# Expert stage: first rows fetched one stage earlier, weight requests on another queue, left-over weight splitting moved ahead of each expert's tiles

### What does this kernel compute?

```python
x = x + L0_attn(layernorm(x)) + L0_ffn(layernorm(x))
xn = layernorm(x)
x = x + L1_attn(xn) + L1_ffn(xn)

def L1_ffn(x, Wg, bg, W1, b1, W2, b2):        # 4096 tokens, D = 256, FF = 1024, E = 8
    gate = softmax(xt @ Wg + bg)
    _, idx = top_k(gate, 2)                    # each token goes to two experts
    sel = one_hot(idx, E).sum(axis=1) > 0
    for e in range(E):
        y = relu(xt @ W1[e] + b1[e]) @ W2[e] + b2[e]
        out = out + sel[:, e:e + 1] * y
```

### What does the change do?

The rows of expert 0's first tile are fetched at the end of `stage_b` into a buffer of their own (with one more block of padding behind expert 0, which now takes two tiles at least). In `stage_c` all requests for weights 1, 2 and 3 and for `b1` are ScalarE's. GpSimd frees `y` at the end of a tile, and `y` starts free. GpSimd splits the pieces left for an expert's successor ahead of the tiles and not behind them, and ScalarE's cast of piece 3 waits for that.

```diff
@@ stage_b @@
+                def first_rows():
+                    sp.wait_ge(w_lo_done, len(names))
+                    sp.wait_ge(padded, 16 * (NE + 2))
+                    for i in range(RM):
+                        sp.wait_ge(sent[i], 32 * NT * ((B - 1 - i) // RM + 1))
+                    sp.dma_start(dispatch.rows, rows[0:TILE, :].rearrange("(t p) d -> p t d", p=P)).then_inc(rows_in, 16)
...
                         if b == B:
                             store(b - 2)
+                            first_rows()
...
@@ stage_c @@
             def _(sp):
-                sp.dma_start(b1_c[:], b1).then_inc(b1_in, 16)
                 sp.sem_inc(x_free, 1)
                 for e in range(NE):
-                    if e + 3 < NE:
+                    if e >= 1 and e + 3 < NE:
                         wait_split(sp, e)
                         load_weights(sp, e + 3)
-                    with sp.Fori(0, tiles_of(sp, e)) as i:
+                    with sp.Fori(0 if e else 1, tiles_of(sp, e)) as i:
                         load(row_of(e, i))
...
             def _(pe):
-                transposes()
+                transposes(dispatch.rows)
...
             def _(act):
                 def cast(e, i, k):
                     w, at = piece(e, i, k)
+                    if k == PIECES // 2 - 1:
+                        act.wait_ge(late_done, e - 2)
                     nc.scalar.copy(w_hi[w][:, at], raw[w][:, at]).then_inc(cast_done[k], 1)
-                x_high()
+                act.dma_start(b1_c[:], b1).then_inc(b1_in, 16)
+                x_high(False)
                 load_weights(nc.scalar, 1)
                 act.dma_start(b2_row[:], b2).then_inc(b2_in, 16)
                 load_weights(nc.scalar, 2)
+                load_weights(nc.scalar, 3)
...
             def _(dve):
                 x_low()
+                dve.sem_inc(y_free, 1)
...
             def _(pool):
-                pool.sem_inc(y_sent, 16 * TB)
...
                 for e in range(NE):
+                    if by_engines(e):
+                        wait_raw(pool, e + 2)
+                        with pool.Fori(pool.value_load(late[0:1, e:e + 1], min_val=0, max_val=PIECES // 2 - 1), PIECES // 2) as i:
+                            split_high(e + 2, i * PIECE + WIDE // 2, PIECE)
+                            split_low(e + 2, i * PIECE + WIDE // 2, PIECE)
+                        pool.sem_inc(late_done, 1)
                     with pool.Fori(0, tiles_of(pool, e)) as i:
-                        settle()
                         load_ids(row_of(e, i))
                         if e == 0:
                             split_high(2, (i % CHUNKS) * CHUNK)
                         send()
                         if e == 0:
                             split_low(2, (i % CHUNKS) * CHUNK)
+                        settle()
...
-                    if by_engines(e):
-                        pool.wait_ge(tile_splits, e)
-                        with pool.Fori(pool.value_load(late[0:1, e:e + 1], min_val=0, max_val=PIECES // 2 - 1), PIECES // 2) as i:
-                            split_high(e + 2, i * PIECE + WIDE // 2, PIECE)
-                            split_low(e + 2, i * PIECE + WIDE // 2, PIECE)
-                        pool.sem_inc(splits, 1)
-                settle()
```

More of the change, by code:

```diff
@@ L48 @@
 MAX_TRIPS = T // TILE
-CAP = T + TILE
+CAP = T + 2 * TILE
 DW = D + 16
@@ L1249, in stage_b @@
         w_lo = {n: sb(f"w{n}_lo", [P, f], F32R) for n, (_, f) in names.items()}
-        raw = {n: sb(f"raw_{n}", [P, f]) for n, (_, f) in names.items()}
+        raw = {"q": dispatch.raw_q, "k": dispatch.raw_k, "v": sb("raw_v", [P, names["v"][1]])}
         RX = 4
@@ L1338, in stage_b @@
         padded = sem("padded")
+        rows_in = sem("rows_in")
         dispatched = sem("dispatched")
@@ L1431, in _ @@
                 sp.wait_ge(dispatched, 16)
-                sp.wait_ge(padded, 16 * (NE + 1))
+                sp.wait_ge(rows_in, 16)
                 for i in range(RX):
@@ L1838, in end_experts @@
                         count = act.value_load(counts[0:1, e:e + 1], min_val=0, max_val=T)
-                        act.dma_start(rows[bass.ds(count + e * CAP, TILE), :].rearrange("(t p) d -> p t d", p=P),
-                                     pad[:]).then_inc(padded, 16)
+                        for at in range(e * CAP, e * CAP + (TILE if e else 2 * TILE), TILE):
+                            act.dma_start(rows[bass.ds(count + at, TILE), :].rearrange("(t p) d -> p t d", p=P),
+                                          pad[:]).then_inc(padded, 16)
                 norm_root(0)
@@ L1994, in stage_c @@
         tile_splits = sem("tile_splits")
+        late_done = sem("late_done")
         low_done = sem("low_done")
         pool_splits = sem("pool_splits")
-        splits = sem("splits")
         x_in = sem("x_in")
@@ L2013, in tiles_of @@
         def tiles_of(eng, e):
-            return eng.value_load(trips[0:1, e:e + 1], min_val=1, max_val=MAX_TRIPS)
+            return eng.value_load(trips[0:1, e:e + 1], min_val=1 if e else 2, max_val=MAX_TRIPS)
         def row_of(e, i):
@@ L2029, in wait_split @@
             elif e > 2:
-                eng.wait_ge(splits, e - 2)
+                eng.wait_ge(tile_splits, e - 2)
+                eng.wait_ge(late_done, e - 2)
         def wait_raw(eng, e):
@@ L2062, in _, with transposes @@
             def _(pe):
-                def transposes():
-                    seen(pe, x_in, 16)
+                def transposes(x):
                     for c in range(KC):
                         for t in range(TB):
-                            last = nc.tensor.transpose(pX[c][:, t * P:(t + 1) * P], x_t[:, t, c * P:(c + 1) * P], ident[:])
+                            last = nc.tensor.transpose(pX[c][:, t * P:(t + 1) * P], x[:, t, c * P:(c + 1) * P], ident[:])
                         last.then_inc(xT_done, 1)
@@ L2098, in _ @@
                             if m == MC - 3:
-                                transposes()
+                                seen(pe, x_in, 16)
+                                transposes(x_t)
                         for m in range(MC - LAG, MC):
@@ L2104, in _, with x_high @@
             def _(act):
-                def x_high():
+                def x_high(release=True):
                     for c in range(KC):
@@ L2109, in x_high @@
                     act.sem_clear(xT_done)
-                    act.sem_inc(x_free, 1)
+                    if release:
+                        act.sem_inc(x_free, 1)
                 def cast(e, i, k):
                     w, at = piece(e, i, k)
+                    if k == PIECES // 2 - 1:
+                        act.wait_ge(late_done, e - 2)
                     nc.scalar.copy(w_hi[w][:, at], raw[w][:, at]).then_inc(cast_done[k], 1)
-                x_high()
+                act.dma_start(b1_c[:], b1).then_inc(b1_in, 16)
+                x_high(False)
                 load_weights(nc.scalar, 1)
@@ L2264, in one_rows, with tile_ends @@
             m[DH * h + g, g, DH * h:DH * h + DH] = 1.0
+    return m
+def tile_ends():
+    m = np.tile(TILE * np.arange(1, MAX_TRIPS, dtype=np.float32), (P, NE, 1))
+    m[:, 0, 0] = -1.0
     return m
@@ L2317, in lay_out @@
         "starts": np.broadcast_to(CAP * np.arange(NE, dtype=np.float32), (P, NT, NE)),
-        "thresholds": np.broadcast_to(TILE * np.arange(1, MAX_TRIPS, dtype=np.float32), (P, NE, MAX_TRIPS - 1)),
+        "thresholds": tile_ends(),
         "lower_d": np.triu(np.ones((P, P), np.float32), 1),
@@ L2341, in __init__ @@
         self.w_lo = sb("w_lo", [P, WIDE], F32R)
+        with ExitStack() as early:
+            self.raw_q = early.enter_context(nc.sbuf_tensor("d_raw_q", [P, KC * D], F32))
+            self.raw_k = early.enter_context(nc.sbuf_tensor("d_raw_k", [P, KC * D], F32))
+        self.rows = sb("rows", [P, 2 * KC * D])[:, 0:TB * DW].rearrange("p (t d) -> p t d", d=DW)
 SCRATCH = {"part": (T, D), "x1": (T + S, D), "latents": ((B + 1) * P, 4 * S), "inverses": (2, 2, GROUP, S),
```

### Where does the old version spend its time?

One profiled execution on the slowest core, in us unless ns is written; L12 is line 12 of the kernel. 1 busy time (PEld: TensorE's weight loads), 2 busy tenths in 40 slices (PEclk: granted clock), 3 DMA queues, 4 the chain that ended last, 5 costly groups with the idle time before them and its releaser, 6 DMA issues. The chain is left out here.

```text
span 2078.3 us, 35394 instructions
## 1 busy us (share of the span) xinstructions
PE 1882.9 (91%) x12820; PEld 1311.8 (63%) x12820; DVE 1244.4 (60%) x1819; ACT 931.8 (45%) x1605; POOL 1270.1 (61%) x824
## 2 busy tenths in 40 slices
PE   6997799999999999999999976888883899998998
PEld 5887444544545454454544545676762899998998
DVE  5775466656565666656666525776763566656343
ACT  5885344334343433434334224433320456776554
POOL 3553588778687887868778643455463664435433
PEclk8999799999999999999999988999996899999999
DMA  4223322232231323213232202132224443332222
GB/s 138 102 107 113 107 58 64 50 96 62 72 82 31 92 62 84 62 38 92 52 102 52 62 32 105 41 96 68 72 67 148 133 86 81 85 77 53 37 47 42
DMA packets 82432, 158.35 MB, mean 76 GB/s; under 512 B 14680, under 2 KB 64088, under 8 KB 76496
## 3 DMA queue, kind: packets, MB, share of 16 engines
q1 hardware_dynamic: 64832, 130.50, 22.6%
q0 software_dynamic: 14592, 18.40, 5.6%
q10 hardware_dynamic: 2880, 7.73, 1.0%
HBM read 80.45 MB, written 44.15 MB: 60 GB/s over the span
## 5 line engine op out<-in xcount | busy, mean ns | idle before, releaser
L1162 ACT ACTIVATE a_pr<-a_pT 128x1024 f32<-128x1024 f32 x256 | 261.8, 1023 | 425.3 <-PE a_pT L940 425.3
L1195 POOL TENSOR_TENSOR a_total<-a_total,a_pr 128x1024 f32<-128x1024 f32 x128 | 320.6, 2505 | 148.9 <-ACT a_pr L1162 148.5
L1051 DVE TENSOR_REDUCE a_row_max<-a_pG 128x2 f32<-128x1024 f32 x256 | 309.1, 1220 | 144.6 <-PE a_pG L914 144.3
L953 PE MATMUL a_pA<-a_pr,a_v 128*64 128x512 f32 x1024 | 277.4, 620 | 0.1
L2154 DVE TENSOR_TENSOR c_h_lo<-c_h,c_h_hi 128x256 fp32r<-128x256 f32 x288 | 151.3, 532 | 181.3 <-ACT c_h_hi L2128 181.0
L2128 ACT ACTIVATE c_h<-c_pU,c_b_c 128x256 f32<-128x256 f32 x288 | 140.8, 489 | 177.9 <-PE c_pU L105 176.6
L1195 POOL TENSOR_TENSOR a_total<-a_pr 128x1024 f32<-128x1024 f32 x64 | 151.7, 2370 | 51.4 <-ACT a_pr L1162 51.1
L1176 POOL TENSOR_TENSOR a_by_cos<-a_by_cos,a_swapped 128x1024 f32<-128x1024 f32 x64 | 155.4, 2429 | 36.7 <-DMA a_swapped<-a_by_sin 36.6
L1183 POOL TENSOR_TENSOR a_qk_lo<-a_by_cos,a_qk_hi 128x1024 fp32r<-128x1024 f32 x64 | 158.7, 2480 | 2.3 <-ACT a_qk_hi L1130 2.3
L1045 DVE TENSOR_TENSOR a_by_sin<-a_pG,a_sin 128x1024 f32<-128x1024 f32 x64 | 78.3, 1224 | 129.4 <-PE a_pG L105 124.7
L2198 POOL DMA_INDIRECT out_x<-c_y,c_ids x72 | 118.0, 1639 | 40.8 <-DVE c_y L2168 24.1
(11 more groups left out here) (271 smaller groups left out, 4986.3 us busy)
## 6 DMA issues: line engine op xcount, KB each, us to landing
a_swapped<-a_by_sin SPq DMA_DIRECT2D x256, 128.0 KB, 2.3
a_inv_by_head<-mid_inverses SPq DMA_DIRECT2D x30, 512.0 KB, 5.8
c_x_t<-mid_rows SPq DMA_DIRECT2D x37, 272.0 KB, 2.9
mid_latents<-f_c_parts SPq DMA_DIRECT2D x8, 1024.0 KB, 3.9
a_latent_parts<-mid_latents SPq DMA_DIRECT2D x8, 1024.0 KB, 7.4
d_raw<-in_weights SPq DMA_DIRECT2D x3, 2048.0 KB, 8.2
c_raw<-in_weights SPq DMA_DIRECT2D x3, 2048.0 KB, 7.7
f_x_t<-in_x SPq DMA_DIRECT2D x8, 512.0 KB, 3.8
```

Of the source, the lines that this page charges most:

```text
L953: last = nc.tensor.matmul(pA[64 * h:64 * h + 64, :], v[:, t, p, h, :], pr[:, n % RP, h, :], start=(t == 0), stop=(t == NT - 1))
L1051: nc.vector.reduce_max(row_max[:, u % 2, :, t], pair[:], AX.X).then_inc(read, 1)
L1162: nc.scalar.activation(pr[:, n % RP, :, :], pT[:], ACT.Exp, scale=SCALE).then_inc(exp_done, 1)
L1195: nc.gpsimd.tensor_tensor(total[:, u % 2, :, :], before, pr[:, n % RP, :, :], ALU.add).then_inc(summed, 1)
```

### What were the times without the change?

| what | value |
|---|---|
| time, median of 3 runs | 2083.79 us |
| profiled execution, its own time | 2079.97 us |
| span of the profiled execution | 2078.3 us |
| TensorE busy, whole span | 1882.9 us (91%) |
| expert stage in the trace | from about 1599.7 us to the end |
| two tiles' transposes apart, steady | 11.82 us (1873.32 to 1885.14 us) |
| from 1900 to 1950 us: TensorE busy | 40.36 of 50 us |
| from 1950 to 2045 us: TensorE busy | 95.00 of 95 us |
| VectorE's `c_h_lo`, `c_y`, one of each | about 0.42 us |

### What happened to the run time?

Run time went up by 0.69%.

| | before | after |
|---|---|---|
| time, median of 4 runs each | 2085.67 us (2082.5 to 2087.86) | 2099.17 us (2096.41 to 2100.63) |
| ratio to before | | 1.0069, 95% interval 1.0057 to 1.0080 |
| span of the profiled execution | 2078.3 us | 2098.5 us |

The kernel before has one more run here than above, 2087.55 us, which moves its median. The change made the kernel slower by 0.69%, 12 to 17 us by the interval. The two profiled executions lie 20.2 us apart, more than that. Part of it lies ahead of what the change is about: the last addition of the second attention on VectorE starts at 1595.77 us before and at 1601.19 us after. From there to the last tile's y it is 474.6 us before (2070.41 us) and 489.4 us after (2090.60 us), 14.8 us more, which fits the medians. So stretches are compared from that point on.

A forecast was written before the change was run, and what follows sets the result against it. TensorE was taken to set the pace, 11.82 us a tile, except at the start and around experts 4 and 5. Terms of -10, +5, +10 and +12 us gave +17 us, 2101 us, 8 times in 10 between 2085 and 2114.

The forecast's parts named there:

- the gain and the loss, of opposite sign: Expert stage: 10 us off at the start, against 5, 10 and 12 us added at experts 1, 2 and 3, 4 and 5.
- Two of its steps, on who waits for y: Free-y wait moves from first to second tile; before, experts 4 and 5 lost 14 us with two y waits.
- The start takes off 10 us.: Start of expert stage: first transposes can start at about 1600 us, expert 1's weights come some 9 us earlier; 10 us off.
- The wait for a free y moves to the second tile.: Start of expert stage: the wait for a free y moves from first to second tile, still behind GpSimd's splitting.
- The new splitting begins 8.5 us after y and takes 3 us, or 11.6 us with four pieces.: Expert boundaries, GpSimd: splitting begins 8.5 us after an expert's last y, done 12 us after y, 20 us with four pieces.
- TensorE stands still 4 us at experts 2 and 3, 12 us at 4 and 5, 8 us at 1.: First tiles: TensorE stops as ScalarE waits for GpSimd's splitting; each stop may add 1 to 2 us of half clock.
- The sum: -10 us at the start, +5 at expert 1, +10 at 2 and 3, +12 at 4 and 5.: Whole expert stage: the terms add up to +17 us, giving 2101 us; slower by over 0.3% at chance 0.74.
- Before, experts 4 and 5 lost their 14 us to two waits for y.: Kernel before, experts 4 and 5: two y waits, 6.15 us and about the same, 14 us with the slow clock behind them.
- The way to a faster kernel that the prediction named: Boundaries: y freed earlier, ScalarE's wait finds GpSimd done, only gains remain: 2068 us; faster by over 0.3% at chance 0.14.

### Why was the prediction right?

The main cause of the slowdown is that ScalarE, which works in order, was made to wait in the middle of each expert's first tile for splitting that GpSimd does only after it has sent the tile before. With that wait alone taken out (its cast pointed at another piece, so that as much work ran) the ratio to the kernel before fell from 1.0069 to 0.9995, 15 us of time. The kernel before, given nothing but the new order of the splitting with its wait, took 2107.68 us, 24 us more than before; given nothing but the early rows and the new weight requests it took 2074.40 us, 10 us less. The 9 us of those 24 that the wait does not explain are what is left with GpSimd's new order and without the wait: the adds of a tile come behind the splitting, and VectorE waits for y. The prediction had the gain and the loss, of opposite sign, and the wait in ScalarE as the loss: 2101 us forecast, 2099.17 us measured. Two of its steps, on who waits for y, did not hold, and the sum did not rest on them.

- *The start takes off 10 us.* Right. From the second attention's last addition to expert 0's last y (the bias addition that ends a tile) the kernel before took 112.4 us, the new one 102.5 us. The first transposes followed that addition after 3.9 us and not 13.2 us. The first y came 13.9 us earlier, and the second and third tiles gave 4.0 us of that back.
- *The wait for a free y moves to the second tile.* Not seen. y of the second tile comes 15.1 us after that of the first, but VectorE waited 0.46 us there, for TensorE. TensorE had stood 2.5 us for a subtraction on VectorE that took 3.4 us beside one on GpSimd, and then ran for 3.5 us at clock 0.51. GpSimd frees y right before it turns to the next tile, and it did that at 1641.36 us, 0.3 us after VectorE took y. So y had been free only for a moment, and without TensorE's stop a wait for it might have shown; no run separates them.
- *The new splitting begins 8.5 us after y and takes 3 us, or 11.6 us with four pieces.* Near. At expert 4 it began 7.7 us after the end of y (1902.1 to 1909.8 us). Four pieces took 9.9 us, so the splitting was done 17.7 us after y, where 20 us was forecast. In the trace of before the pieces took 11.6 us and ran while ScalarE and VectorE still split pieces of the next expert; in the new one these two stand idle for most of it. That was not separated by a run.
- *TensorE stands still 4 us at experts 2 and 3, 12 us at 4 and 5, 8 us at 1.* Right in kind, and mostly too large. TensorE waited 2.4 and 3.9 us at experts 2 and 3, 9.7 and 8.8 us at 4 and 5, and at expert 1 2.3 us, as before, and 3.8 us on top. Behind the stops of 3.8, 9.7 and 8.8 us it ran for about 4 us at clock 0.50, which makes up part of the difference between a stop and its price.
- *The sum: -10 us at the start, +5 at expert 1, +10 at 2 and 3, +12 at 4 and 5.* The trace has -9.9, +6.5, +8.5 and +9.6 us, +14.8 us where +17 was forecast. The error at expert 1 offset part of the other two. That the times themselves lie only 2 us apart is in part luck: the forecast started from 2083.79 us, and the median of before came out 1.9 us higher with its fourth run.
- *Before, experts 4 and 5 lost their 14 us to two waits for y.* This step was wrong in its cause for the first of the two, though not in its size. TensorE stood still twice in that stretch. The first time it stood 6.2 us, at the first product of expert 6. The profile gives no name for the releaser ("remote"), but this product waits by the program for expert 6's weights, whose last piece GpSimd finished at 1919.7 us; TensorE went on at 1920.8 us. VectorE's wait of 6.15 us for y ended at 1921.2 us, released by the same engine, so either alone would explain the gap. With y freed ahead of the splitting and the splitting behind the tiles, y of the tile in question came on time (12.1 us after the one before), and TensorE stood 10.9 us for the weights; experts 4 and 5 with the first two tiles of 6 took 67.7 us against 61.2 us. The second time was as predicted: VectorE waited for y at expert 6's first tile, and TensorE stood 3.5 us for VectorE.

```profile
1940.30 0.76 DVE L2168 TENSOR_TENSOR c_y<-c_pY,c_b_row 128x256 f32<-128x256 f32 x2 [5.73 <-POOLq L2206]
```

  What set the stretch is how long GpSimd was taken up in a row: with y freed first it stood idle 3.6 and 4.0 us ahead of the two splittings, and the stretch grew by 6.5 us. With its old order put back under the early rows and new weight requests it took 61.7 us again.

The Trainium skill says in "PSUM — Partial Sum Buffer", section "Engine vs sequencer instructions", that the queues of ScalarE, VectorE and GpSimd are strict FIFO. The trace agrees: in the first tile of expert 4 TensorE had started the last matmul of m = 7, the last result of the up product, at 1910.13 us, and ScalarE, idle from 1909.95 us, read that result at 1920.67 us, behind the cast that it waited to do.

The way to a faster kernel that the prediction named, ScalarE finding GpSimd already done, never came: ScalarE's wait showed at each of the five experts, 2.9 us at least.

### What carries over to other kernels?

Before a wait is put into an engine's stream, look at what stands behind it in that stream and not only at what it guards: here the piece that was cast was first used more than a tile later, and the result behind it was wanted within about 2 us. Work that is moved "out of the way" on an engine must be counted together with what that engine did while it waited: GpSimd's splitting had filled the 3.5 us in which its adds land, and lost them when y was freed first. A change with two independent parts is worth taking apart: this one held 10 us of gain under 24 us of loss.

### What did the runs show of the hardware?

- A small transfer was slow while large ones were on their way. The rows of the second tile (272 KB) took 12.2 us from request to landing in the kernel after, where 2.9 us is the median of that transfer. Three requests for weights (2048 KB each) and one for `b2` (1024 KB) had gone out within 1.5 us around it, from another engine's queue. TensorE waited 2.9 us for these rows. It is no new wait: in the kernel before they took 11.2 us beside two requests for weights and the one for `b2`, and TensorE waited 2.0 us. The weights of expert 1, first of the three, came in about 8.0 us (request at 1605.83 us, first use at 1613.80 us), as before (7.8 us). By "DMA: Bandwidth & Descriptors", section "Issuing engines are not separate DMA queues", of the Trainium skill, transfers of all issuing engines run on the same 16 DMA engines and interleave; the trace agrees, with DMA at 420 GB/s and its engines busy throughout from 1612 to 1618 us. The rows below are of the first requests of the expert stage, the last number the median us to landing:

```profile
c_raw<-in_weights ACTq DMA_DIRECT2D x2, 2048.0 KB, 11.4
...
c_x_t<-mid_rows SPq DMA_DIRECT2D x2, 272.0 KB, 7.9
```

- A short VectorE subtraction can take as long as a GpSimd one that runs beside it: 3.19 us instead of 0.43 us in the third tile of the kernel after. It ended at 1651.14 us, the GpSimd step, which ran from 1647.87 us for 2.98 us, at 1650.85 us. In expert 0, where GpSimd does such a step in each tile, steady tiles come 12.1 us apart in every kernel, and 11.8 us apart later. That the one causes the other was not shown by a run.

```profile
1646.55 0.43 DVE L2172 TENSOR_TENSOR c_h_lo<-c_h,c_h_hi 128x256 fp32r<-128x256 f32 x1 [0.30 <-ACT c_h_hi L2145]
1647.95 3.19 DVE L2172 TENSOR_TENSOR c_h_lo<-c_h,c_h_hi 128x256 fp32r<-128x256 f32 x1 [0.97 <-ACT c_h_hi L2145]
```
```profile
1647.87 2.98 POOL L2200 TENSOR_TENSOR c_w_lo<-c_raw,c_w_hi  x1
```
